# Squares of queries and keys moved from POOL to ACT and DVE, with a new order of all engines in the projection stage

## Chip, cores and metric

The kernel runs on one core of a Trainium2 chip. The metric is device time in microseconds for one execution, the median of several runs. The profile is of one further execution.

## What is computed

One layer of a gated delta-rule attention with a feed-forward gate, for 16 sequences of 1024 tokens and 256 channels (4 heads of 64), all in float32. Cut to what the projection stage serves:

```python
xn = layernorm(x)                                   # over the 256 channels
q_in = silu(causal_dwconv(xn @ Wq, wq_conv))        # 4 taps per channel
k_in = silu(causal_dwconv(xn @ Wk, wk_conv))
v_in = silu(causal_dwconv(xn @ Wv, wv_conv))
beta = sigmoid(xn @ Wb)
l2norm = lambda t: t * rsqrt(sum(t * t, -1) + 1e-6) # per head: needs the squares of q and k
inv = -(kb @ k.T) * strict_lower                    # per block of 32 tokens: the gram blocks
...
res_gate = sigmoid(xn @ Wres + bres)
x = x + attention(xn) * silu(ffn(xn))
```

## The kernel before

The program has three stages behind one another, each with its own block of instruction streams for the five engines (SP issues most DMAs), and a barrier between them: `phase_project` (the one that is changed), `phase_mix_time` (long and short convolutions over time on PE, inversion of the 32x32 blocks on DVE and POOL) and `phase_recur` (the recurrence and the output).

`phase_project` runs over 32 iterations n of 512 tokens. Tiles are in pairs, u = n % 2. For each engine a function `body(X)` writes out one iteration by hand; `shifted(X, d)` is the iteration d further on, so an engine works in one body on tokens of several iterations: `before` (n-1), `here` (n), `ahead` (n+1), `ahead2`, `ahead3` and so on. `over` unrolls the first and last bodies and loops over the middle. The order within an engine is fixed by its body; between engines it is set by semaphores that count (`since` leaves out waits for a value of zero or less).

What one iteration goes through, with the engine and the line:

- POOL loads x (`load_x`, L308). DVE takes means and variances (`statistics`: bn_stats L367, bn_aggr L371), POOL makes 1/sqrt(var+eps) with an add and a pow (`rstd_of`, L298 and L300), DVE subtracts and scales (`normalize`, L378, four pieces of 128x256).
- PE transposes (`turn_x`, L584), ACT copies out (`evacuate_x`, L484) to xnT. PE projects to six blocks of 128 channels (`project`, L593, four matmul records each), ACT copies each out twice, plain into `pre` and times the last tap into `acc` (`evacuate_proj`, L493 and L494).
- DVE adds the other three taps: `convolve(X, j, first, end)`, L399, 18 steps of 128x512 in an iteration. Each is a scalar_tensor_tensor acc = pre * tap + acc, with two tiles in SBUF as inputs. `halo` (L387) carries three columns over to the odd iterations.
- ACT applies silu in three pieces of 128x1024, two blocks each (`silu`, L505): block order is k, q, k, q, v, v, but it is called by two: pieces 0 and 1 hold the four blocks of keys and queries, piece 2 the values.
- POOL squares these four blocks in one instruction (`square`, L321, 128x2048) into the single tile `sq`. PE sums them over the channels of each head with a matmul with ones (`rows`, L630; L633 adds the beta and gate columns), ACT copies the result out (`take_rows`, L475), PE turns it to tokens (`turn_small`, L643), DVE adds biases (`take_small`, L407), POOL raises to the power of 0.5 or -0.5 (`norms`, L314, 128x32), ACT takes tanh (L462), DVE makes the scalars (`scalars`, L416 to L424), PE and ACT turn and copy scale_tok (L575, L469).
- PE makes the gram blocks (`gram_blocks`, L609) and transposes keys and values (`turn_kv`, L620), ACT copies these out (`copy_gram` L513, `copy_kv` L523), and SP stores all (`store_xnT`, `store_qk`, `store_diag`, `store_kv`, `store_scale`, L216 to L254). PSUM has one bank for x, two each for kv, projections and grams; `rows` reuses the first gram bank.

Of the kernel before, what the change touches and what calls it, by code (L numbers as in the profile page):

```python
# [13 lines left out]
ALU = mybir.AluOpType  # L14
# [60 lines left out]
def phase_project(nc, x, w, NB, ident, token_tab, xnT_d, qkT_d, k_d, v_d, diag_d, scale_d, pad_d):  # L75
# [3 lines left out]
    with ctx:  # L79
# [69 lines left out]
        sq_ready = sem("sq_ready")  # L149
# [45 lines left out]
        def _(sp):  # L195
# [60 lines left out]
            def body(X):  # L256
                before2, here = shifted(X, -2), shifted(X, 0)
                if before2:
                    store_scale(before2)
                if here:  # L260
                    store_xnT(here)
                    store_qk(here)
                    store_diag(here)
                    store_kv(here)
# [11 lines left out]
        def _(pool):  # L276
# [40 lines left out]
            def square(X):  # L317
                n, b, u = X
                since(pool, rows_ready, n)
                pool.wait_ge(act_ready, n * 3 + 2)  # L320
                pool.tensor_tensor(sq[:, :, :], qkvT[u][:, 0:4, :], qkvT[u][:, 0:4, :], ALU.mult)\  # L321
                    .then_inc(sq_ready, 1)

            def body(X):
                before, here, ahead3, ahead5 = shifted(X, -1), shifted(X, 0), shifted(X, 3), shifted(X, 5)
                if ahead3:
                    rstd_of(ahead3)
                if here:
                    square(here)
                if ahead5:  # L330
                    load_x(ahead5)
                if before:
                    norms(before)
# [4 lines left out]
        def _(dve):  # L338
# [87 lines left out]

            def body(X):
                before, here, ahead, ahead3 = shifted(X, -1), shifted(X, 0), shifted(X, 1), shifted(X, 3)
                if here:
                    convolve(here, 0, 0, 3)  # L430
                if ahead3:
                    statistics(ahead3)
                if here:
                    convolve(here, 0, 3, NM)
                    convolve(here, 1, 0, 3)
                if before:
                    take_small(before)
                if here:
                    convolve(here, 1, 3, NM)
                if ahead:  # L440
                    halo(ahead)
                if here:
                    convolve(here, 2, 0, 2)
                    convolve(here, 2, 2, 4)
                if before:
                    scalars(before)
                if here:
                    convolve(here, 2, 4, NM)
                if ahead3:
                    normalize(ahead3)  # L450
# [4 lines left out]
        def _(act):  # L455
# [41 lines left out]
            def silu(X, j):  # L497
                n, b, u = X
                if j == 0:
                    since(act, kv_turned, (n - 1) * 4)  # L500
                    since(act, gram_ready, n - 1)
                    since(act, sq_ready, n - 1)
                    since(act, stored_qkT[u], 16 * b)
                act.wait_ge(tap_step, n * TAP_STEPS + 2 * NM + 2 * j + 2)
                act.activation(qkvT[u][:, 2 * j:2 * j + 2, :], acc[u][:, 2 * j:2 * j + 2, :], ACT.Silu)\  # L505
                    .then_inc(act_ready, 1)

# [18 lines left out]
            def body(X):  # L526
                before, here, ahead, ahead2 = shifted(X, -1), shifted(X, 0), shifted(X, 1), shifted(X, 2)
                if ahead:
                    evacuate_proj(ahead, 0)
                if before:  # L530
                    tanh_of(before)
                if ahead:
                    evacuate_proj(ahead, 1)
                    evacuate_proj(ahead, 2)
                if here:
                    silu(here, 0)
                    silu(here, 1)
                if ahead:
                    evacuate_proj(ahead, 3)
                if here:  # L540
                    silu(here, 2)
                if ahead:
                    evacuate_proj(ahead, 4)
                if here:
                    copy_gram(here)
                    copy_kv(here, 0)
                    copy_kv(here, 1)
                if ahead:
                    evacuate_proj(ahead, 5)
                if here:  # L550
                    copy_kv(here, 2)
                if ahead2:
                    evacuate_x(ahead2, 0)
                if before:
                    take_scales(before)
                if here:
                    take_rows(here)
                if ahead2:
                    evacuate_x(ahead2, 1)
                if here:  # L560
                    copy_kv(here, 3)

# [3 lines left out]
        def _(pe):  # L566
# [57 lines left out]
            def rows(X):  # L624
                n, b, u = X
                pe.wait_ge(gram_free, n + 1)
                pe.wait_ge(sq_ready, n + 1)
# [19 lines left out]
            def body(X):  # L647
                before, here, ahead, ahead2 = shifted(X, -1), shifted(X, 0), shifted(X, 1), shifted(X, 2)
                if before:
                    turn_small(before)  # L650
                if ahead:
                    project(ahead, 0)
                    project(ahead, 1)
                    project(ahead, 2)
                    project(ahead, 3)
                    project(ahead, 4)
                if before:
                    turn_scales(before)
                if here:
                    gram_blocks(here)  # L660
                if ahead:
                    project(ahead, 5)
                if ahead2:
                    turn_x(ahead2, 0)
                if here:
                    turn_kv(here, 0)
                    turn_kv(here, 1)
                    turn_kv(here, 2)
                    rows(here)
                    turn_kv(here, 3)  # L670
                if ahead2:
                    turn_x(ahead2, 1)
# [1517 lines left out]
```

## Time and profile before

| what | value |
|---|---|
| median of 3 runs | 2767.89 us (2763.10 to 2774.56) |
| the profiled execution | 2778.78 us, its span 2777.1 us |
| projection stage in it | 0 to 681.8 us |
| busy over the span | PE 2426.0 us (87%), DVE 2197.3 (79%), POOL 1863.4 (67%), ACT 1503.1 (54%) |
| mean granted TensorE clock | 0.939 of full speed |

The profile shows for each engine what ran and when, and what ended each idle time. PE is TensorE's matmuls, PEld its weight loads, DVE VectorE, ACT ScalarE, POOL GpSimd, SP SyncE. The shares are means over three stages with different limits; for this change the first stage has to be read by itself. Where a row groups several instructions behind one another (x4), its time runs from the start of the first to the end of the last. Instructions of one engine overlap by some hundredths to tenths of a microsecond, so lengths are best taken from start to start. A few per cent of the records can be missing.

### The profile page before, as it was taken

Reading aid. Unit: us, or ns where it says so; the run is one execution under the profiler, and the core shown is the slowest. Engines: PE = TensorE matmul, PEld = TensorE weight load, DVE = VectorE, ACT = ScalarE, POOL = GpSimd, SP = SyncE. Lnnn points to the kernel's source line nnn. Section 1 sums busy time; section 2 is a strip of 40 time slices with the busy share of each in tenths; the row PEclk is TensorE's granted clock in tenths of the full one; section 3 lists DMA queues with packets and bytes.
Section 4 is the critical chain, followed back from the end, with each engine's and each line's share of the span. In section 5 each row is a group of like instructions: output and inputs, shape, how many; then the busy total and the mean of one; then the engine's idle time right before and its main releaser. Section 6 shows DMA issues by size and latency. Waiting matters only on the chain.

```text
span 2777.1 us, 73564 instructions
## 1 busy us (share of the span) xinstructions
PE 2426.0 (87%) x22820; PEld 1805.7 (65%) x22820; DVE 2197.3 (79%) x5766; ACT 1503.1 (54%) x3973; POOL 1863.4 (67%) x1494
## 2 busy tenths in 40 slices
PE   4989999995187755899999999999999999999996
PEld 2544544443177755677777777777777777777774
DVE  5899999995975997367777778777787777777774
ACT  3767777774044323345565555655556555565552
POOL 2565666655888870267777777777777777777775
PEclk9999999997589977589999999999999999999996
DMA  9555555555999976334444444444444444444431
GB/s 333 176 172 171 174 172 177 181 168 168 278 254 285 257 199 185 78 72 102 95 103 108 99 99 95 102 108 101 98 94 102 108 104 96 93 102 108 106 87 38
DMA packets 643090, 391.99 MB, mean 141 GB/s; under 512 B 425209, under 2 KB 591810, under 8 KB 636866
## 3 DMA queue, kind: packets, MB, share of 16 engines
q1 hardware_dynamic: 613458, 332.03, 45.5%
q10 hardware_dynamic: 22704, 34.75, 3.7%
q0 software_dynamic: 6848, 24.24, 3.0%
q8 instruction: 38, 0.62, 0.1%
q14 instruction: 42, 0.34, 0.0%
HBM read 239.14 MB, written 151.78 MB: 141 GB/s over the span
## 4 chain that ended last, share of the span: by engine, by line
PE 50%; DVE 4%; issue 3%; ACT 2%; POOL 1%; SPq 0%; DVEq 0%; DMA 0%; POOLq 0%; ACTq 0%
PE rec_bank L1954 6%; PE rec_bank L1895 5%; PE rec_bank L1987 5%; PE rec_bank L1997 4%; PE rec_bank L2030 4%; PE rec_bank L1936 3%; PE rec_bank L1966 3%; PE rec_bank L2032 3%; PE rec_bank L2079 2%; PE rec_bank L2021 2%; PE rec_bank L1941 2%; PE rec_bank L1976 2%; ACT resid L1761 2%; PE rec_bank L1925 1%; PE rec_bank L1912 1%
## 5 line engine op out<-in xcount | busy, mean ns | idle before, releaser
L399 DVE SCALAR_TENSOR_TENSOR acc<-pre,taps,acc 128x512 f32<-128x512 f32 x576 | 434.8, 817 | 5.4 <-ACT acc L494 5.2
L906 PE MATMUL mix_bank<-chan,toep 128*128 128x128 f32 x1024 | 223.7, 303 | 158.2 <-ACT short L857 65.2
L593 PE MATMUL bank<-xnT,w_qkv 128*128 128x512 f32 x768 | 350.5, 607 | 1.4 <-ACT xnT L484 1.4
L1375 POOL TENSOR_TENSOR roots<-ssq,half_exp 128x24 f32<-128x24 f32 x64 | 278.0, 4343 | 20.7 <-DVE ssq L1496 20.7
L906 PEld LDWEIGHTS mix_bank<-chan,toep 128*128 128x128 f32 x1024 | 169.0, 207 | 165.8 <-issue 118.4
L1761 ACT ACTIVATE resid<-rec_bank 64x256 f32<-64x256 f32 x256 | 97.0, 379 | 328.4 <-PE rec_bank L1954 323.1
L321 POOL TENSOR_TENSOR sq<-qkvT 128x2048 f32<-128x2048 f32 x32 | 126.8, 3961 | 204.4 <-ACT qkvT L505 204.4
L593 PEld LDWEIGHTS bank<-xnT,w_qkv 128*128 128x128 f32 x768 | 142.4, 192 | 160.1 <-issue 110.5
L1355 POOL TENSOR_TENSOR mixed<-short,w_short 128x512 f32<-128x512 f32 x64 | 66.8, 1044 | 241.3 <-DVE w_short L1617 241.3
L846 ACT ACTIVATE chan<-time_buf 128x512 f32<-128x512 f32 x64 | 70.6, 1106 | 273.6 <-PE mix_bank L907 128.2
L907 PE MATMUL mix_bank<-chan,toep 128*72 128x112 f32 x1024 | 193.9, 273 | 0.0
L1954 PEld LDWEIGHTS rec_bank<-resid,inv 64*64 64x64 f32 x2048 | 141.4, 137 | 80.3 <-issue 80.3
L314 POOL TENSOR_TENSOR token_tab<-small,small_exp 128x32 f32 (+1 forms) x32 | 183.5, 5733 | 5.0 <-DVE small L407 4.3
L1954 PE MATMUL rec_bank<-resid,inv 64*64 64x64 f32 x2048 | 176.1, 227 | 2.9 <-DVE resid L1464 0.9
L1343 POOL TENSOR_TENSOR prob<-e_base,logit 128x8 f32<-128x8 f32 x64 | 104.8, 1637 | 107.6 <-DVE logit L1594 107.6
L1741 ACT ACTIVATE gram<-rec_bank 128x192 f32<-128x192 f32 x256 | 70.6, 328 | 187.1 <-PE rec_bank L1895 187.1
L1496 DVE TENSOR_REDUCE ssq<-squares 128x8 f32<-128x512 f32 x256 | 168.2, 677 | 3.0
L493 ACT ACTIVATE pre<-bank 128x512 f32<-128x512 f32 x192 | 115.3, 600 | 95.7 <-PE bank L593 93.8
L789 DVE TENSOR_TENSOR prod_dve<-lower_dve,inv_dve 128x31 f32<-128x31 f32 (+15 forms) x279 | 156.1, 560 | 9.8 <-DVE inv_dve L793 0.2
L1895 PE MATMUL rec_bank<-qkT 64*128 64x256 f32 x1024 | 150.9, 415 | 2.6 <-DVE inv L1435 2.6
L793 DVE TENSOR_TENSOR inv_dve<-inv_dve,prod_dve 128x31 f32<-128x31 f32 (+15 forms) x279 | 142.7, 511 | 9.7 <-DVE prod_dve L789 0.2
L1987 PE MATMUL rec_bank<-resid,attn 128*128 128x64 f32 x1024 | 140.0, 281 | 10.3 <-ACT resid L1761 10.3
(218 smaller groups left out, 7052.6 us busy)
## 6 DMA issues: line engine op xcount, KB each, us to landing
toep<-pad_d SPq DMA_DIRECT2D x256, 200.0 KB, 6.2
qkT_d<-qkvT SPq DMA_DIRECT2D x32, 1024.0 KB, 4.1
qkT<-qkT_d SPq DMA_DIRECT2D x64, 512.0 KB, 3.8
pad_d<-pad SPq DMA_DIRECT2D x2, 8448.0 KB, 41.0
xin<-in_x POOLq DMA_DIRECT2D x32, 512.0 KB, 4.6
xnT_d<-xnT SPq DMA_DIRECT2D x32, 512.0 KB, 3.4
v_d<-v_tok SPq DMA_DIRECT2D x32, 512.0 KB, 2.7
k_d<-k_tok SPq DMA_DIRECT2D x32, 512.0 KB, 3.6
```

The source lines that it names most:

```text
L314: pool.tensor_tensor(token_tab[:, bass.ds(n * SUB, SUB), 0:2 * H], small[:, :, 0:2 * H], small_exp[:, :, :], ALU.pow).then_inc(pow_ready, 1)
L399: dve.scalar_tensor_tensor(acc[u][:, m, :], pre[u][:, m, j:j + ST], taps[:, m, j:j + 1], acc[u][:, m, :], ALU.mult, ALU.add).then_inc(tap_ ...
L593: ins = pe.matmul(proj_bank[m % 2][:, :], w_qkv[:, c, m * P:(m + 1) * P], xnT[u][:, c, :], start=(c == 0), stop=(c == CD - 1))
L789: eng.tensor_tensor(part, lower[:, j + 1:, j:j + 1].broadcast_to([P, below, width]), inv[:, j:j + 1, 0:width].broadcast_to([P, below, widt ...
L906: pe.matmul(sums, toep[t][:, c, kind, 0:P], chan[u][:, c, :], start=True, stop=True)
L907: ins = pe.matmul(sums[0:REACH, :].rearrange("p (b t) -> p b t", t=TPB)[:, :, 1:TPB], toep[t][:, c, kind, P:WT], before, start=False, stop ...
L1375: pool.tensor_tensor(roots[:, 0:3, :], ssq[:, 0:3, :], half_exp[:, 0:3, :], ALU.pow)\
L1496: dve.tensor_reduce(sum_sq, heads(squares[squares_at][:, :, :]), AX.X, ALU.add).then_inc(step, 1)
L1761: act.activation(y[rows, :], y_ps[rows, :], ACT.Copy).then_inc(y_sb, 1)
L1895: ins = pe.matmul(score_bank[e][:, c * 2 * P:(c + 1) * 2 * P].rearrange("p (g t) -> p g t", g=2), qkT[u][rows, 2 * c, a * P:(a + 1) * P], ...
L1954: ins = pe.matmul(y_ps[rows, h * DH:(h + 1) * DH], inv[u][rows, a, h, :], resid[rows, h * DH:(h + 1) * DH], start=False, stop=True, skip_g ...
L1987: ins = pe.matmul(o_ps[:, h * DH:(h + 1) * DH], attn[a][:, h, :], y[:, h * DH:(h + 1) * DH], start=False, stop=True, skip_group_check=True)
```

## The change

The one product on POOL that squared queries and keys becomes two instructions: the first half of `sq` (two of the four blocks) is squared on ACT (`square_q`, activation Square), the second half on DVE (`square_k`, tensor_tensor). `rows` waits for both. Besides, the order of the bodies of all five engines is new. In words: DVE starts its body with `normalize(n+2)` where it ended with `normalize(n+3)`, has `take_small`, `statistics` and `scalars` behind the greater part of the convolution, and ends with the first three steps of iteration n+1 and `square_k`. POOL does `norms(n-2)`, `rstd_of(n+2)`, `load_x(n+3)`. PE spreads the projections over the body and calls `turn_small` at its end for the same iteration. ACT and SP follow. The diff:

```diff
@@ -146,7 +146,8 @@
         halo_ready = sem("halo_ready")
         tap_step = sem("tap_step")
         act_ready = sem("act_ready")
-        sq_ready = sem("sq_ready")
+        sq_q_ready = sem("sq_q_ready")
+        sq_k_ready = sem("sq_k_ready")
         kv_turned = sem("kv_turned")
         kv_free = sem("kv_free")
         gram_ready = sem("gram_ready")
@@ -254,14 +255,15 @@
                              scale_T[u][:, :].rearrange("r (c i) -> r c i", c=NBLK)).then_inc(stored_scale[u], 16)
 
             def body(X):
-                before2, here = shifted(X, -2), shifted(X, 0)
+                before2, before, here = shifted(X, -2), shifted(X, -1), shifted(X, 0)
+                if before:
+                    store_diag(before)
+                    store_kv(before)
                 if before2:
                     store_scale(before2)
                 if here:
                     store_xnT(here)
                     store_qk(here)
-                    store_diag(here)
-                    store_kv(here)
 
             over(sp, body)
             for u in range(2):
@@ -314,23 +316,14 @@
                 pool.tensor_tensor(token_tab[:, bass.ds(n * SUB, SUB), 0:2 * H], small[:, :, 0:2 * H],
                                    small_exp[:, :, :], ALU.pow).then_inc(pow_ready, 1)
 
-            def square(X):
-                n, b, u = X
-                since(pool, rows_ready, n)
-                pool.wait_ge(act_ready, n * 3 + 2)
-                pool.tensor_tensor(sq[:, :, :], qkvT[u][:, 0:4, :], qkvT[u][:, 0:4, :], ALU.mult)\
-                    .then_inc(sq_ready, 1)
-
             def body(X):
-                before, here, ahead3, ahead5 = shifted(X, -1), shifted(X, 0), shifted(X, 3), shifted(X, 5)
+                before2, ahead2, ahead3 = shifted(X, -2), shifted(X, 2), shifted(X, 3)
+                if before2:
+                    norms(before2)
+                if ahead2:
+                    rstd_of(ahead2)
                 if ahead3:
-                    rstd_of(ahead3)
-                if here:
-                    square(here)
-                if ahead5:
-                    load_x(ahead5)
-                if before:
-                    norms(before)
+                    load_x(ahead3)
 
             over(pool, body)
 
@@ -424,18 +417,20 @@
                 dve.tensor_tensor(scale_tok[:, :, :], sig[:, :, 0:H], inv_k2[:, :, :], ALU.mult)\
                     .then_inc(small_step, 1)
 
+            def square_k(X):
+                n, b, u = X
+                since(dve, rows_ready, n)
+                dve.wait_ge(act_ready, n * 3 + 2)
+                dve.tensor_tensor(sq[:, 2:4, :], qkvT[u][:, 2:4, :], qkvT[u][:, 2:4, :], ALU.mult)\
+                    .then_inc(sq_k_ready, 1)
+
             def body(X):
-                before, here, ahead, ahead3 = shifted(X, -1), shifted(X, 0), shifted(X, 1), shifted(X, 3)
-                if here:
-                    convolve(here, 0, 0, 3)
-                if ahead3:
-                    statistics(ahead3)
+                before, here, ahead, ahead2, ahead3 = shifted(X, -1), shifted(X, 0), shifted(X, 1), shifted(X, 2), shifted(X, 3)
+                if ahead2:
+                    normalize(ahead2)
                 if here:
                     convolve(here, 0, 3, NM)
                     convolve(here, 1, 0, 3)
-                if before:
-                    take_small(before)
-                if here:
                     convolve(here, 1, 3, NM)
                 if ahead:
                     halo(ahead)
@@ -443,11 +438,17 @@
                     convolve(here, 2, 0, 2)
                     convolve(here, 2, 2, 4)
                 if before:
-                    scalars(before)
+                    take_small(before)
                 if here:
                     convolve(here, 2, 4, NM)
                 if ahead3:
-                    normalize(ahead3)
+                    statistics(ahead3)
+                if before:
+                    scalars(before)
+                if ahead:
+                    convolve(ahead, 0, 0, 3)
+                if here:
+                    square_k(here)
 
             over(dve, body)
 
@@ -499,11 +500,17 @@
                 if j == 0:
                     since(act, kv_turned, (n - 1) * 4)
                     since(act, gram_ready, n - 1)
-                    since(act, sq_ready, n - 1)
+                    since(act, sq_k_ready, n - 1)
                     since(act, stored_qkT[u], 16 * b)
                 act.wait_ge(tap_step, n * TAP_STEPS + 2 * NM + 2 * j + 2)
                 act.activation(qkvT[u][:, 2 * j:2 * j + 2, :], acc[u][:, 2 * j:2 * j + 2, :], ACT.Silu)\
                     .then_inc(act_ready, 1)
+
+            def square_q(X):
+                n, b, u = X
+                since(act, rows_ready, n)
+                act.wait_ge(act_ready, n * 3 + 1)
+                act.activation(sq[:, 0:2, :], qkvT[u][:, 0:2, :], ACT.Square).then_inc(sq_q_ready, 1)
 
             def copy_gram(X):
                 n, b, u = X
@@ -527,38 +534,37 @@
                 before, here, ahead, ahead2 = shifted(X, -1), shifted(X, 0), shifted(X, 1), shifted(X, 2)
                 if ahead:
                     evacuate_proj(ahead, 0)
+                    evacuate_proj(ahead, 1)
+                if here:
+                    silu(here, 0)
                 if before:
                     tanh_of(before)
+                if here:
+                    silu(here, 1)
+                    silu(here, 2)
                 if ahead:
-                    evacuate_proj(ahead, 1)
                     evacuate_proj(ahead, 2)
-                if here:
-                    silu(here, 0)
-                    silu(here, 1)
-                if ahead:
                     evacuate_proj(ahead, 3)
                 if here:
-                    silu(here, 2)
+                    square_q(here)
+                    copy_kv(here, 0)
+                    copy_gram(here)
                 if ahead:
                     evacuate_proj(ahead, 4)
-                if here:
-                    copy_gram(here)
-                    copy_kv(here, 0)
-                    copy_kv(here, 1)
-                if ahead:
                     evacuate_proj(ahead, 5)
                 if here:
-                    copy_kv(here, 2)
+                    copy_kv(here, 1)
                 if ahead2:
                     evacuate_x(ahead2, 0)
-                if before:
-                    take_scales(before)
                 if here:
-                    take_rows(here)
+                    copy_kv(here, 2)
                 if ahead2:
                     evacuate_x(ahead2, 1)
                 if here:
                     copy_kv(here, 3)
+                    take_rows(here)
+                if before:
+                    take_scales(before)
 
             over(act, body)
 
@@ -624,7 +630,8 @@
             def rows(X):
                 n, b, u = X
                 pe.wait_ge(gram_free, n + 1)
-                pe.wait_ge(sq_ready, n + 1)
+                pe.wait_ge(sq_q_ready, n + 1)
+                pe.wait_ge(sq_k_ready, n + 1)
                 pe.sem_inc(waits_passed, 1)
                 for j in range(4):
                     pe.matmul(gram_bank[0][j * BLK:(j + 1) * BLK, :], head_ones[:, j, :], sq[:, j, :],
@@ -646,30 +653,34 @@
 
             def body(X):
                 before, here, ahead, ahead2 = shifted(X, -1), shifted(X, 0), shifted(X, 1), shifted(X, 2)
-                if before:
-                    turn_small(before)
                 if ahead:
-                    project(ahead, 0)
-                    project(ahead, 1)
                     project(ahead, 2)
                     project(ahead, 3)
-                    project(ahead, 4)
-                if before:
-                    turn_scales(before)
-                if here:
-                    gram_blocks(here)
-                if ahead:
-                    project(ahead, 5)
                 if ahead2:
                     turn_x(ahead2, 0)
                 if here:
+                    gram_blocks(here)
                     turn_kv(here, 0)
+                if ahead:
+                    project(ahead, 4)
+                if here:
                     turn_kv(here, 1)
+                if before:
+                    turn_scales(before)
+                if ahead:
+                    project(ahead, 5)
+                if here:
+                    rows(here)
                     turn_kv(here, 2)
-                    rows(here)
+                if ahead2:
+                    turn_x(ahead2, 1)
+                if here:
                     turn_kv(here, 3)
                 if ahead2:
-                    turn_x(ahead2, 1)
+                    project(ahead2, 0)
+                    project(ahead2, 1)
+                if here:
+                    turn_small(here)
 
             over(pe, body)
```

## Rows read from the trace of the kernel before

**Rows 1.** Stretch, length, busy time of PE, PEld, DVE, ACT, POOL (records), clock, DMA.
```profile
100.00:640.00 540.00, 503.19 (x5503) 265.89 (x5502) 518.96 (x960) 391.71 (x720) 342.34 (x133) 0.99 0.52 173
681.80:2777.10 2095.30, 1834.84 (x16516) 1493.76 (x16516) 1594.30 (x4613) 1045.11 (x3139) 1467.29 (x1322) 0.93 0.51 126
```

**Rows 2.** Three lines of DVE, 100 to 640 us: min/median/max ns, first and last start.
```profile
L399 DVE SCALAR_TENSOR_TENSOR acc<-pre,taps,acc x498: 717/745/4116, 99.9 to 639.4; 128x512 f32<-128x512 f32 x166
...
L378 DVE SCALAR_TENSOR_TENSOR xn<-xin,mv,rstd x105: 470/475/3841, 99.5 to 614.7; 128x256 f32<-128x256 f32 x105
...
L416 DVE RECIPROCAL inv_k<-small x27: 235/246/252, 116.9 to 625.8; 128x16 f32<-128x16 f32 x27
```

**Rows 3.** Timeline of DVE: start, length, instruction, count, idle before and releaser.
```profile
305.77 4.03 DVE L399 SCALAR_TENSOR_TENSOR acc<-pre,taps,acc 128x512 f32<-128x512 f32 x6
309.72 0.22 DVE L407 TENSOR_TENSOR small<-bank,small_bias 128x64 f32<-128x64 f32 x1
...
314.48 0.25 DVE L416 RECIPROCAL inv_k<-small 128x16 f32<-128x16 f32 x1
...
315.11 4.78 DVE L399 SCALAR_TENSOR_TENSOR acc<-pre,taps,acc 128x512 f32<-128x512 f32 x2
319.81 1.66 DVE L378 SCALAR_TENSOR_TENSOR xn<-xin,mv,rstd 128x256 f32<-128x256 f32 x4
```

**Rows 4.** Timeline of POOL in the same iteration and the next.
```profile
309.29 0.57 POOL L298 TENSOR_TENSOR var_eps<-mv,ln_eps 128x4 f32<-128x4 f32 x1
309.94 1.53 POOL L300 TENSOR_TENSOR rstd<-var_eps,ln_exp 128x4 f32<-128x4 f32 x1
315.74 3.60 POOL L321 TENSOR_TENSOR sq<-qkvT 128x2048 f32<-128x2048 f32 x1 [4.28 <-ACT qkvT L505]
...
322.98 5.80 POOL L314 TENSOR_TENSOR token_tab<-small,small_exp 128x32 f32 x1
```

**Rows 5.** Timeline of DVE and POOL, an early iteration, 80 to 90 us.
```profile
81.45 1.40 DVE L367 BATCH_NORM_STATS2 bn<-xin 128x6 f32<-128x256 f32 x4
81.47 3.60 POOL L321 TENSOR_TENSOR sq<-qkvT 128x2048 f32<-128x2048 f32 x1 [24.04 <-ACT qkvT L505]
...
83.29 2.99 DVE L399 SCALAR_TENSOR_TENSOR acc<-pre,taps,acc 128x512 f32<-128x512 f32 x2
```

**Rows 6.** Timeline of PE, 300 to 342 us.
```profile
306.95 8.83 PE L593 MATMUL bank<-xnT,w_qkv 128*128 128x512 f32 x20
...
315.82 1.29 PE L609 MATMUL bank<-qkvT 64*32 64x32 f32 x128
```

**Rows 7.** Timeline of ACT, 300 to 342 us.
```profile
319.92 1.06 ACT L505 ACTIVATE qkvT<-acc 128x1024 f32<-128x1024 f32 x1 [3.20 <-DVE acc L399]
320.89 0.58 ACT L493 ACTIVATE pre<-bank 128x512 f32<-128x512 f32 x1
321.36 0.68 ACT L494 ACTIVATE acc<-bank,taps 128x512 f32<-128x512 f32 x1
```

**Rows 8.** Lines of ACT in the last stage: Square of 128x512, and the Gelu load.
```profile
L1787 ACT ACTIVATE squares<-time_buf x63: 629/631/632, 1141.6 to 2691.8; 128x512 f32 x58, 128x512 f32<-128x512 f32 x5
...
L1811 ACT ACT_TABLE_LOAD  x1: 1283/1283/1283, 1160.6 to 1160.6; - x1
```

**Rows 9.** A product of 128x1024 on DVE, second stage, beside POOL's inversion.
```profile
L773 DVE TENSOR_TENSOR lower_dve<-lower_dve,scale_dve x9: 1206/1381/1630, 687.9 to 1066.7; 128x1024 f32<-128x1024 f32 x9
```

**Rows 10.** Timeline of POOL, 10 to 30 us, DVE idle.
```profile
16.77 1.02 POOL L300 TENSOR_TENSOR rstd<-var_eps,ln_exp 128x4 f32<-128x4 f32 x1
```

**Rows 11.** Timelines: ACT at the start, PE, DVE and POOL at the stage's end.
```profile
67.83 0.60 ACT L484 ACTIVATE xnT<-bank 128x512 f32<-128x512 f32 x1 [9.90 <-DMA xnT_d<-xnT]
...
668.73 3.01 PE L620 MATMUL bank<-ident,qkvT 128*128 128x128 f32 x12 [4.77 <-issue]
...
675.57 0.23 DVE L407 TENSOR_TENSOR small<-bank,small_bias 128x64 f32<-128x64 f32 x1 [12.83 <-PE bank L643]
...
675.87 5.43 POOL L314 TENSOR_TENSOR token_tab<-small,small_exp 128x32 f32<-128x32 f32 x1 [4.29 <-DVE small L407]
```

## Prediction

> **What bounds the kernel now.** I read the busy shares of the three stages first. The change touches only the projection stage, 0 to 681.8 us of the 2777.1 us span; what comes behind it [rows 1] starts behind a barrier, so every microsecond that the stage loses or gains should reach the end. In the stage's steady part PE is 503.19/540 = 93% busy and DVE 518.96/540 = 96%, ACT 73%, POOL 63% [rows 1]. DVE is the fuller, but does it set the pace? One iteration (512 tokens) takes (625.8 - 116.9)/26 = 19.57 us [rows 2].
>
> Next, what DVE does in it. Start to start, from its timeline [rows 3]: six convolution steps 309.72 - 305.77 = 3.95, so 0.658 each and 18 x 0.658 = 11.85; take_small 0.13; scalars 315.11 - 314.48 = 0.63; normalize four times 0.4 = 1.59; the statistics 83.29 - 81.45 = 1.84 [rows 5]; the halo copy every second time, 0.05. Sum 16.1. The missing 3.4 us is one instruction in each iteration: the longest convolution step took 4116 ns against a median of 745, the longest normalize piece 3841 against 475 [rows 2], both 3.37 us too long. The pair at 315.11 took 4.78 us where a pair takes 1.4 [rows 3], and POOL's square ran from 315.74 for 3.60 us [rows 4]. So 16.1 + 3.37 = 19.5: DVE stands still while POOL squares, and that is the stage's pace. Two counter-examples confirm the cause. While the square of 81.47 to 85.07 ran, bn_stats, which has one tile as input, kept its pace (4 in 1.40), and the convolution behind it then waited until 85.07 [rows 5]. And POOL's pow of 5.80 us [rows 4] stretches nothing: the six steps from 305.77 ran during one.
>
> The Trainium skill ("SBUF — State Buffer", Who interferes with whom) says this: a VectorE instruction with two SBUF inputs contends with a GpSimd instruction that reads SBUF, and the later one blocks fully until the first is done. The 3.37 us agree; the same rule would have a 5.8 us pow block too, and there the trace disagrees.
>
> **The change, part by part.**
>
> 1. POOL's square of 128x2048 goes: DVE gains 3.37 us per iteration, all of it on the path. For POOL it is 3.6 us less.
>
> 2. square_k, a product of 128x1024 on DVE. Nothing of the kind runs in this stage; the nearest row is the same form in the next one, 1206 ns at the least, 1630 at the most [rows 9]. Following instructions overlap by about 0.1 us, so 1.1 to 1.6; I take 1.13, as no POOL product of this size is beside it any more. DVE's own work becomes 16.1 + 1.13 = 17.2 us.
>
> 3. square_q on ACT, 128x1024: the silu of that size takes 1.06 [rows 7], a Square of 512 0.631 beside a Copy of 512 0.60 [rows 7, 8], so 1.0 net. ACT goes from 391.71/27.6 = 14.2 to 15.2 us of an 18 us iteration: hidden, unless it needs a table load. Square ran behind the Gelu load at 1160.6 to the end with no other load [rows 8]; whether Silu's table holds it no row shows. Bounds 0 and two loads of 1.283; I take 0.
>
> 4. PE has the same matmuls, 503.19/27.6 = 18.2 us busy, of which the modelled ends before each wait are up to 0.8: so 17.4 to 18.2. This is the new neighbour.
>
> 5. The new order makes a ring that was not there. DVE now begins its body with normalize(n+2), which needs POOL's rstd(n+2); POOL does rstd behind norms, whose pow needs take_small of that previous body. Before, rstd had been ready 8 us when normalize came (309.94 + 1.53 against 319.81 [rows 3, 4]). Now, from the start of one normalize: normalize 1.59, thirteen convolution steps 8.55, half a halo 0.04 = 10.2 to take_small; 0.30 until pow starts (675.57 to 675.87 [rows 11]); pow 5.77; then add and rstd, 0.65 + 1.53 beside a busy DVE [rows 4], about 1.3 in all beside an idle one, where rstd takes 1.02 [rows 10]. The ring is 18.4 with the first pair, 17.6 with the second. DVE has work until 17.2, so POOL meets a busy DVE for the first 1 us only: I take 18.3.
>
> I then walk the other engines through one body with DVE's clock at 0 at normalize. Silu 0, 1, 2 end at 10.1, 11.6, 12.8 (the tanh, behind take_small, sits between the first two). PE: gram blocks 11.7 to 12.9 (1.29 with the modelled end [rows 6]), turn_kv 0 to 13.4; projection 4 needs evacuation 2, done at 13.85 (1.05 per pair [rows 7]), so a wait of 0.4; projection 5 ends 18.0; rows need the copy of gram (17.05), square_q (15.9) and square_k (17.3): no wait; rows to 19.9, turn_kv 2, turn_x 1, turn_kv 3 to 21.4, two projections to 25.0 (8.83 for five with the modelled end, 1.73 each [rows 6]), turn_small to 25.95, the next two to 29.4, turn_x 0 to 29.9; the next gram blocks are due at 18.3 + 11.7 = 30.0. PE's ring is 18.2. It fits, with 0.1 to spare. The stores and the load of x wait longer in their queues than before, but are due late: SP issues the store of xnT(n) near 5 and its buffer is wanted at 20; POOL issues the load of x at 0 and its statistics start at 11.7. I cost them at nothing.
>
> **The sum.** The start is fixed by a DMA: ACT waits until 67.83 for a store of xnT behind the copies of pad that SP issued first [rows 11], and nothing of that moves. From there PE now does two projections (3.5 us, up to twice that at half clock) before turn_small(0), so take_small(0) comes near 76 and, 8.1 later, body 2 begins at 84.1; that gives back some 4 us. 27 bodies of 18.3: 578.2. Body 29 without statistics goes at PE's 18: 596. Body 30 has neither statistics nor normalize: 17.2 - 1.6 - 1.8 = 13.8, to 610. In body 31 fifteen convolution steps and take_small, 10.0: the last convolution ends at 620. Before it ended at 675.57 - 12.83 = 662.7 [rows 11]. Gain 42.7 us. The 19 us from there to 681.8 hold 4.77 us in which PE waited for its instructions [rows 11], not for the square; I leave them alike. The profiled execution took 2778.8 us (span 2777.1 and 1.7 around it); it becomes 2736. It stood 10.9 above the median of the runs, 2767.9; so the median becomes **2725 us**, 1.55% less. 0.1 us of the iteration is worth 2.7 us.
>
> **Rivals.**
> - *PE is the bound and the ring is short* (iteration 17.6: rstd uncontended, PE at its 17.4). For: rows 10. Against: my walk, where PE has waits that its bare sum lacks. Gain 43 + 27 x 0.7 = 62: 2706.
> - *The two rings trip over each other* (19.0 to 19.4). square_k and rstd meet; if POOL's add waits out a whole square_k and the rstd another DVE instruction, up to 0.7 more; a late PE delays silu's buffers. For: rstd takes 1.53 beside a busy DVE, 1.02 beside an idle one [rows 4, 10]. Gain 13 to 24: 2744 to 2755.
> - *Square is not in Silu's table* (slower). Place: ACT between evacuation 3 and the copies, two loads of 1.283 in each body. The copy of gram moves to 19.6, rows end 21.5, the second of PE's projections 27.3, the next evacuation 28.3, gram blocks 32.2: iteration 20.45, 0.9 over now: 2768 + 28 = 2796. It decides as soon as one load adds more than 1.3 us to ACT's chain. 
> - *The stretch stays* because it is not the square's (the change doesn't do what it says): 19.57 + 1.13 = 20.7, 2767.9 + 31 x 1.13 = 2803. Against: the stretch ends with the square each time [rows 3, 4, 5].
>
> **How the numbers follow.** My forecast (iteration 17.9 to 18.8, gains 29 to 54, 2714 to 2739): 0.66. PE-bound and short: 0.09. Tripping: 0.14. Table loads: 0.06. Stretch stays, or another stall of over 1.3 us per body: 0.05. The range 2703 to 2748 holds the first two and half of the third. What a measurement can tell from no change is about 0.5%, 14 us: an iteration of 19.1 or less is faster. Faster 0.86, same 0.04, slower 0.10.
>
> **What would show it.** Right: no STT over 1 us in the stage; L378 preceded by about 1 us of idle, released by POOL's rstd; the reciprocal of scalars every 18.3 us; last convolution near 620; the next stages as long as before. Wrong: table loads in the stage; PE waiting over 1 us for the copies of v or k; a square_k over 1.5 us; DVE waiting for ACT at the first step of an iteration; a stage of 681 us.

## The result: 24 us faster, where 43 were forecast

| | before | after |
|---|---|---|
| median | 2767.89 us (9 runs) | 2743.69 us (9 runs, 2735.07 to 2757.92) |
| ratio of after to before | | 0.9918, 95% interval 0.9897 to 0.9938 |
| span of the profiled execution | 2777.1 us | 2753.7 us |
| projection stage | 681.80 us | 658.65 us |
| the stages behind it | 2095.3 us | 2095.05 us |

The gain is small but clear of the noise, as the interval leaves out 1. The whole of it is in the stage that was changed: the two spans differ by 23.4 us, the stages by 23.15.

The profile after, the counterpart of [rows 1] and [rows 2]: busy time of PE, PEld, DVE, ACT, POOL from 100 to 640 us; then min/median/max of two lines of DVE.

```profile
100.00:640.00 540.00, 513.00 (x5675) 272.48 (x5673) 484.42 (x1023) 435.14 (x771) 237.00 (x108) 0.99 0.54 180
```
```profile
L392 DVE SCALAR_TENSOR_TENSOR acc<-pre,taps,acc x470: 741/747/758, 102.7 to 589.5; 128x512 f32<-128x512 f32 x157
...
L424 DVE TENSOR_TENSOR sq<-qkvT x32: 1212/1219/1223, 52.4 to 638.3; 128x1024 f32<-128x1024 f32 x32
```

PE has risen to 95% of these 540 us, DVE has fallen to 90%. No convolution step is longer than 758 ns, where the longest took 4116: the stretch is gone. square_k (L424) takes 1.22 us in all 32 iterations.

What replaced the stretch stands in the timeline of DVE and POOL, one iteration (the counterpart of [rows 3, 4]):

```profile
300.07 0.22 DVE L400 TENSOR_TENSOR small<-bank,small_bias 128x64 f32<-128x64 f32 x1
...
300.52 5.74 POOL L316 TENSOR_TENSOR token_tab<-small,small_exp 128x32 f32 x1 [10.03 <-DVE small L400]
305.97 1.22 DVE L424 TENSOR_TENSOR sq<-qkvT 128x1024 f32<-128x1024 f32 x1
306.24 1.01 POOL L300 TENSOR_TENSOR var_eps<-mv,ln_eps 128x4 f32<-128x4 f32 x1
307.33 1.01 POOL L302 TENSOR_TENSOR rstd<-var_eps,ln_exp 128x4 f32<-128x4 f32 x1
308.48 1.67 DVE L371 SCALAR_TENSOR_TENSOR xn<-xin,mv,rstd 128x256 f32<-128x256 f32 x4 [1.29 <-POOL rstd L302]
318.76 0.22 DVE L400 TENSOR_TENSOR small<-bank,small_bias 128x64 f32<-128x64 f32 x1
```

This is the ring of the prediction, a closed chain in which each step waits for the one before and the last starts the first again. From start to start, from take_small at 300.07 to the next at 318.76: to the pow 0.45 us, pow 5.72, add 1.09, rstd to the next normalize 1.15, normalize to take_small 10.28. The sum is one iteration, 18.6 to 18.7 us, and DVE idles 1.29 of it. The add takes 1.01 us here, and 0.19 with DVE idle (order_only below): it began 0.27 into square_k and ended with it. The Trainium skill ("SBUF — State Buffer", Who interferes with whom) has a VectorE instruction with two SBUF inputs block a GpSimd instruction that reads SBUF until it is done; this trace agrees.

### The profile page after: what moved, and what is told of

Its sections match the earlier page's. It is cut to its first block, busy times and chain, and to the rows that moved or that the text cites. A ratio compares the mean times of both kernels' runs of the same rounds, so it can differ in the third digit from the quotient of the medians.

```text
span 2753.7 us, 73659 instructions
## 1 busy us (share of the span) xinstructions
PE 2417.0 (88%) x22820; PEld 1799.6 (65%) x22820; DVE 2142.9 (78%) x5798; ACT 1533.8 (56%) x4005; POOL 1737.4 (63%) x1462
## 4 chain that ended last, share of the span: by engine, by line
PE 51%; DVE 4%; issue 3%; ACT 2%; POOL 0%; SPq 0%; DVEq 0%; DMA 0%; POOLq 0%; ACTq 0%
PE rec_bank L1965 6%; PE rec_bank L1906 5%; PE rec_bank L1998 5%; PE rec_bank L2008 4%; PE rec_bank L2041 4%; PE rec_bank L1947 3%; PE rec_bank L1977 3%; PE rec_bank L2043 3%; PE rec_bank L2090 3%; PE rec_bank L2032 2%; PE rec_bank L1952 2%; PE rec_bank L1987 2%; ACT resid L1772 2%; PE rec_bank L1936 1%; PE rec_bank L1923 1%
## 5 line engine op out<-in xcount | busy, mean ns | idle before, releaser
L392 DVE SCALAR_TENSOR_TENSOR acc<-pre,taps,acc 128x512 f32<-128x512 f32 x576 | 391.8, 747 | 15.1 <-ACT acc L495 15.1
L599 PE MATMUL bank<-xnT,w_qkv 128*128 128x512 f32 x768 | 365.2, 613 | 11.0 <-ACT xnT L485 10.3
L1386 POOL TENSOR_TENSOR roots<-ssq,half_exp 128x24 f32<-128x24 f32 x64 | 277.6, 4338 | 20.7 <-DVE ssq L1507 20.7
L1998 PEld LDWEIGHTS rec_bank<-resid,attn 128*128 128x128 f32 x1024 | 129.2, 198 | 29.0 <-ACT resid L1772 29.0
L2041 PE MATMUL rec_bank<-w_ffn,xnT 128*128 128x256 f32 x512 | 140.5, 398 | 7.4 <-DVE gate L1676 7.4
```

The source lines that it names most:

```text
L392: dve.scalar_tensor_tensor(acc[u][:, m, :], pre[u][:, m, j:j + ST], taps[:, m, j:j + 1], acc[u][:, m, :], ALU.mult, ALU.add).then_inc(tap_ ...
L599: ins = pe.matmul(proj_bank[m % 2][:, :], w_qkv[:, c, m * P:(m + 1) * P], xnT[u][:, c, :], start=(c == 0), stop=(c == CD - 1))
L1386: pool.tensor_tensor(roots[:, 0:3, :], ssq[:, 0:3, :], half_exp[:, 0:3, :], ALU.pow)\
L1998: ins = pe.matmul(o_ps[:, h * DH:(h + 1) * DH], attn[a][:, h, :], y[:, h * DH:(h + 1) * DH], start=False, stop=True, skip_group_check=True)
L2041: pe.matmul(out_ps[:, a, :], xnT[u][:, c, a * P:(a + 1) * P], w_ffn[:, c, :], start=(c == 0), stop=False)
```

## The experiments

The third stage took between 1658 and 1679 us in different profiles though no kernel changed it, which is as large as the effects looked for. The first stage is steady: 658.65 and 658.75 us in two profiles of the same kernel. So each kernel is read by its first stage and by its iteration there, from take_small to take_small over 11 to 15 iterations (before: over the 26 of [rows 2]). Odd and even iterations differ (18.23 and 18.46 us in rstd_first), so these means hold to about 0.01 us. The row of the changed kernel is (449.18 - 169.64)/15 = 18.64:

```profile
169.64 0.22 DVE L400 TENSOR_TENSOR small<-bank,small_bias 128x64 f32<-128x64 f32 x1
...
449.18 0.22 DVE L400 TENSOR_TENSOR small<-bank,small_bias 128x64 f32<-128x64 f32 x1
```

| kernel | iteration, us | first stage, us | time, us | ratio to before, 95% interval |
|---|---|---|---|---|
| before | 19.57 | 681.8 | 2767.9 | |
| changed (again) | 18.64 | 658.65 (658.75) | 2743.7 (2742.2) | 0.9918 (0.9917) |
| squares_only | 18.58 | 656.5 | 2746.9 | 0.9929, 0.9905 to 0.9953 |
| half_square | 18.58 | 658.3 | 2741.8, one run | |
| order_only | 22.15 | 755.7 | 2837.4, one run | |
| two_pows_after | 24.04 | 813.0 | 2901.5, one run | |
| two_pows_open | 18.35 | 654.7 | 2741.5, one run | |
| rstd_first | 18.35 | 651.2 | 2740.0 | 0.9900, 0.9875 to 0.9924 |
| act_squares (again) | 18.35 | 645.0 (646.0) | 2727.7 (2731.6) | 0.9859 (0.9867, 0.9852 to 0.9882) |
| old_order_act | 19.40 | 683.6 | 2767.7 | 1.0005, 0.9993 to 1.0016 |
| pe_fill | 19.29 | 684.1 | 2768.7 | 1.0001, 0.9988 to 1.0014 |

**The mark.** 

> The changed kernel once more, on the chip of the three that follow. Theory A (an iteration is the ring normalize, ten to thirteen convolution steps, take_small, pow, add, rstd, next normalize: 18.67 us in its profile): about 2744 us, iteration 18.6 to 18.7. Every rival expects the same of this run; it is the mark for the others.

It came out so.

**Squares moved, old order.** In the kernel before, `square` leaves POOL, `square_q` follows silu 2 on ACT, and DVE gets

```diff
                     convolve(here, 2, 4, NM)
+                    square_k(here)
                 if ahead3:
                     normalize(ahead3)
```

> The kernel before with the squares on ACT and DVE and its old order of all engines. Theory A: no stretch, DVE has 17.25 us of work and no ring; PE in the old order took 18.6 to 18.9 us from gram blocks to gram blocks wherever DVE did not hold it, so iteration 18.7 and about 2744 us: the moved squares alone give the whole gain and the new order nothing. Rival O (the new order is what makes the gain usable): less than half the gain, 2756 us or more. Rival D (DVE alone sets the pace): 17.3 us, 2706.

18.58 us and 656.5: theory A, nearly to the figure. DVE now waits for silu, its second half being squared right behind the last convolution step; the row is that of square_k over 27 iterations (count, busy us, mean ns, idle before it).

```profile
L423 DVE TENSOR_TENSOR sq<-qkvT 128x1024 f32<-128x1024 f32 x27 | 33.1, 1225 | 33.2 <-ACT qkvT L505 33.2
```

That wait, 1.23 us each time, is DVE's spare time: 17.3 + 1.2 is the iteration that PE sets. PE is busy for 348.7 of the 360 us from 200 to 560. The moved squares alone shorten the stage by 25.3 us, the whole change by 23.15, and the intervals of the two times overlap: the new order adds nothing to this pair of squares.

**New order, square back on POOL.** In the changed kernel `square_q` and `square_k` go, and POOL's body ends with the square:

```diff
                 if ahead3:
                     load_x(ahead3)
+                if here:
+                    square(here)
```

> The changed kernel's order, with the one square of 128x2048 back on POOL, behind the load of x. Theory A: the ring then holds the square too: silu 1 ends 11.6 us after normalize, square to 15.3 (and DVE held for 3.4 of them), pow to 21.1, add and rstd to 23.2: iteration 23 us, about 2768 + 30 x 3.5 = 2873 us. Rival (order and squares are separate gains, the order is worth something by itself): under 2768 us.

22.15 us, and 74 us longer in the stage than before: the sign and the mechanism of theory A, 0.9 us short of its 23. From the pow to the next normalize the ring took 6.8 us (324.81 to 331.63), where the expectation had 7.9. The rival that the order is worth something by itself falls. The timelines of POOL and DVE:

```profile
321.25 3.59 POOL L323 TENSOR_TENSOR sq<-qkvT 128x2048 f32<-128x2048 f32 x1 [11.16 <-ACT qkvT L506]
324.81 5.44 POOL L316 TENSOR_TENSOR token_tab<-small,small_exp 128x32 f32 x1
330.23 0.19 POOL L300 TENSOR_TENSOR var_eps<-mv,ln_eps 128x4 f32<-128x4 f32 x1
330.50 1.01 POOL L302 TENSOR_TENSOR rstd<-var_eps,ln_exp 128x4 f32<-128x4 f32 x1
```
```profile
321.19 1.40 DVE L369 BATCH_NORM_STATS2 bn<-xin 128x6 f32<-128x256 f32 x4
...
323.18 1.70 DVE L420 TENSOR_SCALAR sig<-tanh_half 128x32 f32<-128x32 f32 x1
...
331.63 1.67 DVE L380 SCALAR_TENSOR_TENSOR xn<-xin,mv,rstd 128x256 f32<-128x256 f32 x4 [4.34 <-POOL rstd L302]
```

The square lies in the ring with its 3.6 us. In this order it meets bn_stats first, which it does not hold (four in 1.40 us), and then a tensor_scalar of 0.12 us, which took 1.70 and ended with the square.

**Half the square on POOL**, the other half on ACT (`square_q` behind silu 2), old order.

```diff
-pool.tensor_tensor(sq[:, :, :], qkvT[u][:, 0:4, :], qkvT[u][:, 0:4, :], ALU.mult)
+pool.tensor_tensor(sq[:, 2:4, :], qkvT[u][:, 2:4, :], qkvT[u][:, 2:4, :], ALU.mult)
```

> The kernel before with half the square (128x1024) on POOL and the other half on ACT. Theory A (DVE instructions with two inputs in SBUF stand still for as long as POOL's product runs): the longest convolution step is 0.745 + about 1.6 = 2.4 us instead of 4.1, and the stage is as short as with no square on POOL, 655 to 662 us, because DVE's 16.1 + 1.6 = 17.7 us are below what PE takes in this order, 18.6. Rival (a fixed cost of meeting any POOL product): still 4.1 us and 19.5 us per iteration, stage 681.

The longest convolution step is 2384 ns, 1.64 us over its median, with half the elements; the whole square made it 3.37. The stretch grows with POOL's product and is not a fixed price for meeting it.

Its line of convolution steps, min/median/max:

```profile
L400 DVE SCALAR_TENSOR_TENSOR acc<-pre,taps,acc x522: 719/744/2384, 100.2 to 639.4; 128x512 f32<-128x512 f32 x174
```

Nor is it always DVE that is held. Two iterations behind one another, the half square on POOL and the convolution steps beside it:

```profile
308.51 3.74 POOL L322 TENSOR_TENSOR sq<-qkvT 128x1024 f32<-128x1024 f32 x1 [7.92 <-ACT qkvT L506]
327.14 2.07 POOL L322 TENSOR_TENSOR sq<-qkvT 128x1024 f32<-128x1024 f32 x1 [6.39 <-ACT qkvT L506]
```
```profile
308.43 2.07 DVE L400 SCALAR_TENSOR_TENSOR acc<-pre,taps,acc 128x512 f32<-128x512 f32 x3
327.38 3.71 DVE L400 SCALAR_TENSOR_TENSOR acc<-pre,taps,acc 128x512 f32<-128x512 f32 x3
```

In the first, DVE's steps began 0.08 us ahead and kept their pace, and POOL's product took 3.74 us, some 1.9 longer than its shortest (1.89); in the second POOL began 0.24 us ahead and took 2.07, and DVE's three steps took 3.71. The one that was running first kept its pace. The iteration is that of squares_only, 18.58 us, although part of the stretch is left: DVE had that much to spare.

**The ring opened.** The changed kernel with

```diff
-                if before2:
-                    norms(before2)
                 if ahead2:
                     rstd_of(ahead2)
+                if before2:
+                    norms(before2)
```

> The changed kernel with POOL's body reordered: rstd of n+2 ahead of the pow of n-2, so the pow no longer lies between take_small and the next normalize. Theory A: the ring is gone, DVE no longer waits 1.2 us at normalize, PE is next, whose period was 18.1 us early in the stage where nothing held it: iteration 18.15, 27 x 0.5 = 13 us less than the changed kernel, 2731 us. Rival P (PE and its hand-offs to ACT set 18.67, the wait for rstd only fills what DVE has to spare): iteration 18.67, 2744 us, and DVE idles elsewhere instead.

The iteration falls to 18.35, the stage by 7.4 us, not 13: the ring did set the pace of the changed kernel, and PE, 0.3 us behind it, is next. PE is slower in the loop than the 18.1 that I read off the early iterations. The times of the two, 2742.2 and 2740.0, are too close to tell apart. DVE no longer waits for rstd, it waits 28 us in all for ACT's copies of projections, and these wait for PE (69 us in all); the row holds us in all, times, longest:

```profile
DVE acc L392 <- ACT acc L495: 28.1, 29, 2.9
```

**The ring doubled, closed and open.** `norms` does its pow twice, the first time into a spare tile: once in the changed kernel, once with rstd and the load of x ahead of it.

```diff
                 pool.wait_ge(small_sb, n + 1)
+                pool.tensor_tensor(pow_spare[:, :, :], small[:, :, 0:2 * H], small_exp[:, :, :], ALU.pow)
```

> The changed kernel with POOL's pow of norms done twice (the first result into a spare tile). Theory A: the pow lies in the ring, so an iteration is 18.67 + 5.75 = 24.4 us, the stage 658.7 + 30 x 5.75 = 831 us, the whole 2915. Rival P (the wait for rstd only fills DVE's spare time): POOL is busy 8.6 + 5.8 of 18.7 us and hides it; 2744, or a few us more.

> The doubled pow of two_pows_after, but with POOL's rstd and the load of x ahead of it, so that it is not in the ring. Theory A: POOL has 14 us of work in an iteration of 18.35 and the second pow costs nothing: iteration 18.35, stage 645 to 652 us, where two_pows_after took 24.04 and 813. Rival (a busy POOL slows DVE or the ring closes through take_small, which waits for the pow before): over 19 us.

In the ring the second pow costs 24.04 - 18.64 = 5.4 us an iteration (5.75 were expected, and a stage of 831 us, not 813); outside it, 18.35 against the 18.35 of rstd_first, nothing. The stage came to 654.7, 2.7 us above what was expected: in the last body nothing hides the second pow, and the last two of 5.4 us each end the stage. POOL's two pows in each (after, then open):

```profile
290.31 5.88 POOL L317 TENSOR_TENSOR pow_spare<-small,small_exp 128x32 f32<-128x32 f32 x1 [9.99 <-DVE small L402]
296.17 6.23 POOL L318 TENSOR_TENSOR token_tab<-small,small_exp 128x32 f32 x1
```
```profile
301.70 5.65 POOL L317 TENSOR_TENSOR pow_spare<-small,small_exp 128x32 f32<-128x32 f32 x1
307.33 5.74 POOL L318 TENSOR_TENSOR token_tab<-small,small_exp 128x32 f32 x1
```

**Both halves on ACT.** rstd_first without `square_k`, and

```diff
-                act.wait_ge(act_ready, n * 3 + 1)
-                act.activation(sq[:, 0:2, :], qkvT[u][:, 0:2, :], ACT.Square).then_inc(sq_q_ready, 1)
+                act.wait_ge(act_ready, n * 3 + 2)
+                act.activation(sq[:, :, :], qkvT[u][:, 0:4, :], ACT.Square).then_inc(sq_q_ready, 1)
```

> rstd_first with both halves of the square on ACT, none on DVE: DVE has 1.13 us less, ACT 1.0 more. Theory A, second form (PE bounds rstd_first): iteration 18.35, stage 651 us as in rstd_first, the 1.13 turn into DVE waiting for ACT. Rival D (DVE's work still sets it, and the moved square costs what it takes): 27 x 1.1 = 30 us less, stage 621. Rival T (ACT's longer chain holds PE's rows back): stage over 656.

18.35 again: a DVE with 1.13 us less to do changes no iteration, it waits 58 us for ACT in place of 28. PE is the bound, as theory A had it; its stage of 651 us did not come, the stage is 645. PE's timeline in this kernel, one iteration, is back to back but for two short waits:

```profile
315.93 1.29 PE L605 MATMUL bank<-qkvT 64*32 64x32 f32 x128
...
324.51 0.66 PE L580 MATMUL bank<-ident,xn 128*128 128x128 f32 x4 [0.29 <-ACT xnT L476]
...
325.93 3.69 PE L589 MATMUL bank<-xnT,w_qkv 128*128 128x512 f32 x8 [0.33 <-ACT xnT L476]
...
334.31 1.29 PE L605 MATMUL bank<-qkvT 64*32 64x32 f32 x128
```

From gram blocks to gram blocks it is 18.38 us. Yet the stage is 6 us shorter than in rstd_first, and this kernel is the fastest of the study:

> The kernel of act_squares once more, on the chip of the next two (rstd ahead of pow, both halves of the square on ACT). Iteration 18.35 us as there, 2725 to 2733 us. If its stage comes out at 645 us again and not at the 651 of rstd_first, the 6 us between the two are not chance: they lie where PE waits for its instructions, as their steady iterations are the same.

It repeated, 646.0 us. The 6 us lie outside the steady iterations. Of take_small to take_small, 3.7 us are in one iteration near the loop's entry (21.89 us in rstd_first, 18.19 here), 0.7 between bodies 29 and 30 and 1.4 in the last. At the entry PE of rstd_first stands 1.99 us and its next projection takes 2.93 us instead of 1.88; PE of act_squares does not stop there. The profile marks such a stop `issue`: the engine waited for nothing that it shows. The expectations and the prediction call it PE waiting for its instructions; no run shows what it waited for, nor why this kernel is spared.

**The same in the old order.** squares_only with the same edit.

> The kernel before with its old order and the whole square on ACT (128x2048). Theory A: DVE has 16.1 us and is free, PE in the old order sets the iteration as it did in squares_only and half_square, 18.58; stage about 656 us, 2744. The new order of PE is then worth 27 x 0.23 = 6 us against this. Rival: without square_k DVE no longer waits 1.2 us for silu, and the iteration falls to 18.2 or less, stage 645: the old order would be as good as the new one.

Both expectations failed: 19.40 us, and no gain over before. ACT's square of 1.93 us (1.07 in squares_only) stands between silu 2 and the copies of projection 4, gram, v and k. In each iteration PE waits 1.08 us for a copy of v, where it waited 0.25 in squares_only, and DVE 1.84 for the copy of a projection:

```profile
303.72 0.66 PE L618 MATMUL bank<-ident,qkvT 128*128 128x128 f32 x4 [1.08 <-ACT v_tok L520]
```

So the new order, with rstd ahead of the pow, is worth something after all, 1.05 us an iteration once ACT does the whole square (19.40 against 18.35). In act_squares PE never waits for a copy of v. Why it does not, whether by the order of ACT's copies or by that of PE's work, no run separates.

**PE's hand-offs covered.** rstd_first, with another order on PE (below), the same on ACT's copies, and square_k ahead of the next iteration's first steps on DVE.

```diff
-                if ahead:
-                    project(ahead, 5)
                 if here:
                     rows(here)
-                    turn_kv(here, 2)
+                if ahead:
+                    project(ahead, 5)
                 if ahead2:
                     turn_x(ahead2, 1)
                 if here:
+                    turn_kv(here, 2)
                     turn_kv(here, 3)
```

> rstd ahead of pow as in rstd_first, and PE's order changed so that its hand-offs to ACT are covered: rows, projection 5, turn_x 1, turn_kv 2 and 3 (ACT's copies in the same order), with square_k ahead of the first three steps of the next iteration. In rstd_first an iteration took 18.3 to 18.4 us, gram blocks to gram blocks on PE (301.79, 320.10, 338.48), and PE stood only at turn_x 1 and at the next projection, 0.28 and 0.33 us in the profile and up to 0.2 more of modelled ends. Theory A, second form (PE with these hand-offs is the bound there): they go, iteration 17.7 to 17.9, the stage 13 us shorter than the 651.2 us of rstd_first, about 638, the whole 2728. Rival Q (a ring through DVE and ACT, conv, silu, evacuation, sets 18.35): no change or longer, stage 650 or more.

It failed: 19.29 us, and rival Q is right in kind. As I read the timeline, projection 5 behind `rows` makes its copy late for DVE's step on block 5, DVE idles 1.93 us there, silu and copy_gram follow, and `rows` waits 0.61 us for that copy: a new ring of 19.3 us. Three orders were changed at once, and no run tells which of them it needs.

```profile
323.49 4.73 DVE L392 SCALAR_TENSOR_TENSOR acc<-pre,taps,acc 128x512 f32<-128x512 f32 x7 [1.93 <-ACT acc L495]
```

## Why the prediction was right, and by how much it was not

- *The bound and its cause*: right. The stretch was the square's and shrank with it (half_square), its removal is the gain (squares_only), and it was the part of the change that mattered.
- *The time*: 2743.7 us lies in the range of 2703 to 2748, near its upper end, but not in the 2714 to 2739 that had 0.66. The gain is 24 us where 43 were forecast: the mechanism was right and two sizes were not.
- *square_k at 1.13*: 1.22, 1.14 from start to start. *square_q at 1.0, no table load*: the stage holds the same two loads as before; that rival is out. *PE's ring at 18.2*: 18.35 in the loop.
- *The ring*: right as a mechanism, shown by closing and doubling it; its size was off. I had 18.4 and 17.6 as its bounds and took 18.3; it is 18.64, above both. Take_small starts up to 0.1 later, the pow 0.12 later, and add and rstd take their full 2.2 us: I had let the idle DVE shorten them, but square_k held the add.
- *The sum*: the first mis-sized term is the 27 bodies of 18.3. take_small of body 29 was due at 588.4 and came at 597.5, 9.1 us of the miss of 19.6 (the stage was to end at 639.05 and ended at 658.65); it would have been 10.6 but for a start 1.5 us earlier than I had it. About 8 of the 10.6 are the longer iteration. The other 2.4 are one iteration of 21.08 us at the loop's entry, where PE stood 1.7 us and its next projection took 3.5 us in place of 1.9; the sum had no term for that. PE there:

```profile
135.70 0.28 PE L615 MATMUL bank<-qkvT 64*32 64x32 f32 x11 [1.72 <-issue]
...
136.47 3.54 PE L599 MATMUL bank<-xnT,w_qkv 128*128 128x512 f32 x4
```

- *The end*: the other 10.5 us, mis-sized as well. From take_small of body 29 to the end of the last convolution step I gave 31.6 us, it took 40.4 (597.5 to 637.9); from there to the stage's end it took 20.7 in place of 19.1. In the 40.4, the next take_small came 21.3 us later: PE stood 2.90 us, its next projection took 3.29 us instead of 1.88 (granted clock 0.50 of full speed, 1.2 GHz, from 604.6 to 607.4 us; 1.00 in the loop), and DVE waited 5.36 us for the copy that hangs on it. The one behind that came 17.6 us later, where I had 13.8, with no stop of PE, but with 3.7 us of DVE waiting for ACT's copies. A second stop of PE, 3.08 us, came behind the last convolution. The timelines of PE, then DVE, of the changed kernel:

```profile
603.60 0.28 PE L615 MATMUL bank<-qkvT 64*32 64x32 f32 x11 [2.90 <-issue]
...
604.58 3.29 PE L599 MATMUL bank<-xnT,w_qkv 128*128 128x512 f32 x4
...
642.53 0.32 PE L615 MATMUL bank<-qkvT 64*32 64x32 f32 x3 [3.08 <-issue]
```
```profile
609.12 0.75 DVE L392 SCALAR_TENSOR_TENSOR acc<-pre,taps,acc 128x512 f32<-128x512 f32 x1 [5.36 <-ACT acc L495]
```

I had priced such a stop once, behind the last convolution, and the last bodies by the work of one engine, where the chain between engines counts.
- *The rival of two rings tripping* described the add waiting out square_k, and rstd another instruction. The first came (1.09 us, where I had 0.65 beside a busy DVE: 0.4, not 0.7), the second did not (rstd 1.01). The time lies at the lower edge of its 2744 to 2755.
- *A slip*: by my own 2.7 us for 0.1 us of the iteration, a gain of 14 us belongs to an iteration of 19.4, not 19.1.

## What to carry to other kernels

When a product leaves POOL, count what DVE gets back from the longest against the median of its instructions with two SBUF inputs. Then ask which ring between engines is next: sum its hand-offs from start to start, and price each step as beside a busy engine. A new order has to be judged together with who does the work: here it is worth nothing to one split of the square, 1 us an iteration to another (with rstd put ahead), and costs 2.6 us with the square left where it was. The first and last bodies are unrolled code with waits of their own; do not price them as the loop.

## What the runs showed of the hardware

- Of a POOL product and a stream of DVE steps with two inputs in SBUF, the one that began first kept its pace and the other stood: POOL took 3.74 us for the product in one iteration, DVE 3.71 us for three steps in the next (half_square).
- POOL's pow of 5.7 us did not slow such a stream: beside the second pow of two_pows_open (from 307.33) seven steps took 4.72 us, as they do elsewhere.
- A tensor_scalar of 128x32 on DVE took 1.70 us instead of 0.12 beside POOL's square, bn_stats its normal time (order_only).
- Between 100 and 600 us PE stood 1.3 to 4.0 us at the gram blocks with nothing shown to wait for (`issue`), in kernels that differ only in the order or the place of a few instructions; in order_only it did not. The two kernels that were profiled twice had the same value again (1.7 and 1.3 us). Behind a stop of 1.7 us the granted clock was 0.52 of full speed (136.5 to 139.9 us of the changed kernel).
- The last stage of unchanged code took 1678.9, 1678.9, 1665.8 and 1658.3 us in four profiles (before, changed, changed again, squares_only): effects under 10 us are read from the stage that was edited.
